# Applying Wv in every iteration in place of folding it into the GRU weights

## The edit

The fold of Wv into the input gate weights goes away. Wv is transposed on TensorE, scaled and kept as four more units, and in each iteration four V units act on the update and their result `vs` (split in two halves, in the buffer `cx`) feeds the input gates. Gate units are now split straight from the loaded weights: 12 of Wh, 4 of Wv, 12 of Wi, in tile groups 4 to 10 of iteration 1. The prologue loads and computes in another order, the ring has eight buffers, and the tail has several moves.

```diff
-GATE_UNITS = 6 * C
+GATE_UNITS = 7 * C
-WRING = 7
+WRING = 8
+GATE_FIRST = 4
+H_AT, V_AT, I_AT = (4, 14, 20, 26), 7, (11, 17, 23, 29)
...
@@ loads (SP)
+            load_qk(wqk_in, slice(0, C // 2))
+            sp.dma_start(sm[:, :], small).then_inc(small_in, 16)
+            sp.dma_start(x_s, x[0].rearrange("(t p) d -> p t d", p=P)).then_inc(x_in, 16)
+            load_qk(wqk_rest_in, slice(C // 2, C))
...
             for j in range(RING):
                 load_ctx(0, j)
+            sp.dma_start(wv_s, wv.rearrange("(c p) e -> p c e", p=P)).then_inc(wv_in, 16)
+            sp.dma_start(wh_s, wh_u.rearrange("p a g c e -> p (a g c e)")).then_inc(wh_in, 16)
+            sp.dma_start(wiT, wi_t.rearrange("(c p) e -> p c e", p=P)).then_inc(wi_in, 16)
...
@@ prologue (PE): 12 of these go away
-            def gate_product(n):
-                c, gt = n // 3, n % 3
...
-                for k in range(C):
-                    ins = mm(ps[4 + n % 4][:, :], wv_s[:, k, c * P:(c + 1) * P], wiT[:, k, gt * D:(gt + 1) * D], k == 0, k == C - 1)
+            def turn_wv(f):
                 for c in range(C):
+                    ins = turn(ps[(1, 2, 3, 1)[f]][:, c * P:(c + 1) * P], wv_s[:, f, c * P:(c + 1) * P])
+                ins.then_inc(wv_turned, 1)
...
@@ first iteration (ACT)
+                    for n in range(2 * RING):
+                        full(n // RING, n % RING)
+                        if n < GATE_GROUPS:
+                            weight_square(n)
...
@@ gates (PE)
-                    unit_part(u0 + 3, B[0], qu, False, True, ready=updates_ready if a == 0 else None)
+                    unit_part(u0 + 2, B[2], hs, True, True)
+                    if a == 0:
+                        for f in range(C):
+                            unit_part(V_AT + f, ps[f], qu, True, True, ready=updates_ready if f == 0 else None)
+                    unit_part(i0, B[0], vs, False, True, ready=values_ready if a == 0 else None)
...
-                    unit_part(u0 + 4, B[3], qu, True, True)
-                    unit_part(u0 + 5, B[1], qu, False, True)
+                    unit_part(i0 + 1, B[3], vs, True, True)
+                    unit_part(i0 + 2, B[1], vs, False, True)
...
@@ the split of its result (ACT, then DVE)
+                for f in range(C):
+                    act.wait_ge(unit_used, it * UNITS + V_AT + f + 1)
+                    split_high(vs[:, 0, f], ps[f][:, :], 1 / S_W, slot_v_high)
...
+                for f in range(C):
+                    dve.wait_ge(slot_v_high, C * it + f + 1)
+                    dve.scalar_tensor_tensor(vs[:, 1, f], ps[f][:, :], 1 / S_W, vs[:, 0, f], ALU.mult, ALU.subtract).then_inc(slot_v_low, 1)
...
@@ tail: the attention maximum's halves move from DVE to POOL
-            def set_m(h):
-                nm = aw[:, 96 + 4 * (h % 2):100 + 4 * (h % 2)]
-                dve.wait_ge(s_max, 4 * h + 4)
-                step(dve.tensor_scalar(qm[:, h % 4, :, 0], nm, 1 / S_MAX, None, ALU.mult))
-                dve.scalar_tensor_tensor(qm[:, h % 4, :, 1], nm, 1 / S_MAX, qm[:, h % 4, :, 0], ALU.mult, ALU.subtract)\
-                    .then_inc(m_set, 1)
+            def set_m(h):
...
+                pool.tensor_scalar(qm32[:, h % 2], nm, 1 / S_MAX, None, ALU.mult).then_inc(m_step, 1)
...
+                pool.tensor_copy(qm[:, h % 4, :, 0], qm32[:, h % 2]).then_inc(m_step, 1)
...
+                pool.tensor_tensor(qm[:, h % 4, :, 1], qm32[:, h % 2], qm[:, h % 4, :, 0], ALU.subtract).then_inc(m_set, 1)
...
+            set_m(0)
+            set_m(1)
             for h in range(H):
+                if h + 2 < H:
+                    set_m(h + 2)
                 low_p(h)
...
@@ tail (PE)
-            busy(12, ps[0])
+            busy(8, ps[0])
...
                 st_product(h)
-                if h + 1 < H:
-                    turn_m(h + 1)
                 if h + 2 < H:
                     for k in range(3):
                         s_product(h + 2, k)
+                if h + 1 < H:
+                    turn_m(h + 1)
```

More of the change, by code:

```diff
@@ L147, in take @@
             return region(base, n)
-        w_all = take(GATE_UNITS * GU).rearrange("p (a g c e) -> p a g c e", a=C, g=6, c=C)
-        w_units = w_all.rearrange("p a g c e -> p (a g c e)")
         wiT = take(C * 3 * D).rearrange("p (c e) -> p c e", c=C)
+        wv_t = take(C * GU)
+        wh_s = take(3 * C * GU)
         wv_s = take(C * D).rearrange("p (c e) -> p c e", c=C)
@@ L329, in ahead, with gate_unit, unit_at @@
             return g + (j + k) // RING, (j + k) % RING
-        def gate_unit(g, j):
-            return w_units[:, bass.ds((g * GATE_LANES + j) * GU, GU)]
+        vs = cx[:, :, :].rearrange("p a d -> p (a d)").bitcast(F16).rearrange("p (a c t) -> p a c t", a=2, c=C)
+        def gate_unit(kind, g, j):
+            if kind == 2:
+                at = (g - GATE_FIRST - H_GROUPS - V_GROUPS) * D + j * P
+                return wiT[:, :, bass.ds(at, P)]
+            at = (g - GATE_FIRST - H_GROUPS * kind) * (GATE_LANES * GU) + j * GU
+            return (wh_s, wv_t)[kind][:, bass.ds(at, GU)].rearrange("p (c e) -> p c e", c=C)
+        GATE_SCALE = (aw[:, 125:126], aw[:, 124:125], aw[:, 126:127])
+        GATE_KINDS = ((0, GATE_FIRST, GATE_FIRST + H_GROUPS),
+                      (1, GATE_FIRST + H_GROUPS, GATE_FIRST + H_GROUPS + V_GROUPS),
+                      (2, GATE_FIRST + H_GROUPS + V_GROUPS, GATE_FIRST + GATE_GROUPS))
+        def unit_at(u):
+            if u < QK_UNITS:
+                return u
+            if V_AT <= u < V_AT + C:
+                return QK_UNITS + 3 * C + u - V_AT
+            for a in range(C):
+                if H_AT[a] <= u < H_AT[a] + 3:
+                    return QK_UNITS + 3 * a + u - H_AT[a]
+                if I_AT[a] <= u < I_AT[a] + 3:
+                    return QK_UNITS + 4 * C + C * (0, 2, 1)[u - I_AT[a]] + a
         def is_first(g):
@@ L412, in turn_all @@
                 turn_and_load(g, j)
-                if j < GATE_LANES:
-                    store_unit(g - 1, j)
+                store_unit(g - 1, j)
             for j in range(RING):
                 turn_and_load(0, j)
-            tiles(sp, turn_all, 1, GATE_GROUPS + 1)
-            tiles(sp, turn_and_load, GATE_GROUPS + 1, NG - 1)
+            tiles(sp, turn_and_load, 1, GATE_FIRST + 1)
+            tiles(sp, turn_all, GATE_FIRST + 1, GATE_FIRST + GATE_GROUPS + 1)
+            tiles(sp, turn_and_load, GATE_FIRST + GATE_GROUPS + 1, NG - 1)
             for j in range(RING):
@@ L440, in _ @@
             load_units(1, 0, QK_UNITS)
-            sp.wait_ge(part_low, NT)
+            tiles(sp, lambda g, j: load_pt(1, g, j), 0, 1)
+            sp.wait_ge(unit_used, UNITS)
             for first, last, k in PASSES:
@@ L444, in load_square @@
                     load_pt(1, g, j)
[L445 to L449, removed]
+                    sp.wait_ge(cx_sq, NT + g * RING + j - (2 * RING - 1))
+                    sp.dma_start(cx[:, j, :], tail_src(k, g - 1, j)).then_inc(cx_in[j], 16)
+                tiles(sp, load_square, first + 1, last + 1)
+            tiles(sp, lambda g, j: load_pt(1, g, j), PASSES[-1][1] + 1)
             load_units(1, QK_UNITS, UNITS)
@@ L465, in _ @@
             for g in range(HG):
-                sp.wait_ge(att_low, g + 1)
+                if g < HG - 1:
+                    sp.wait_ge(att_low, g + 1)
+                else:
+                    sp.wait_ge(last_att_low, 1)
                 sp.dma_start_transpose(att_t[:, g].rearrange("p i a t -> p (i a) t"),
@@ L516, in iteration @@
                         row_scale(0, j)
-                    pool.wait_ge(norm_in, 2)
-                    power(st[:, 17:18], st[:, 19:20], 1, pool_pow)
+                    power_at = GATE_FIRST - 1
                     def scale_ahead(g, j):
                         row_scale(*ahead(g, j, LEAD_S))
-                    tiles(pool, scale_ahead, 0, NG - 1)
+                    tiles(pool, scale_ahead, 0, power_at)
+                    pool.wait_ge(norm_in, 2)
+                    power(aw[:, 121:123], aw[:, 124:126], 2, pool_pow)
+                    tiles(pool, scale_ahead, power_at, NG - 1)
                 if it == 1:
@@ L531, in add_square @@
                                 .then_inc(cx_ms, 1)
-                        tiles(pool, add_square, first_g, last_g)
+                        tiles(pool, add_square, first_g + 1, last_g + 1)
                     pool.wait_ge(norm_in, 3)
@@ L652, in gate_high, with square_wqk, put_slots @@
-            def gate_high(g, j):
-                if is_first(g):
+            def square_wqk(c):
+                act.wait_ge(wqk_kept, c + 1)
+                act.activation(ah[:, c // 2, c % 2], wqk[:, c], ACT.Square, accum_out=aw[:, 104 + c:105 + c]).then_inc(wqk_sq, 1)
+            def put_slots(c):
+                act.wait_ge(x_turned, c + 1)
+                act.activation(h32[:, c], ps[4 + c][:, :], ACT.Copy).then_inc(slots_copied, 1)
+                act.wait_ge(slots_copied, c + 1)
```

(169 more changed lines are left out.)

222 lines of the change are left out of this document (92 added, 130 removed).

## The program it belongs to

```python
# slot attention over a context of 8192 rows, 3 iterations; d = 512, 512 slots
Pn = rmsnorm(P, input_norm_w)
k_proj = Pn @ Wk.T;  v_proj = Pn @ Wv.T
for _ in range(3):
    q = rmsnorm(slots, slot_norm_w) @ Wq.T
    attn = softmax((q @ k_proj.T) * scale, axis=slots)
    attn = attn / (attn.sum(axis=context) + EPS)
    updates = attn @ v_proj
    slots = gru_cell(updates, slots, gru_wi, gru_wh, gru_bi, gru_bh)   # gates r, z, n
x = x + slots
# then: self-attention with 16 heads and rotary embedding, then a mixture of 6 experts, both residual
```

## The kernel as it stood

| | before |
|---|---|
| median of 3 runs | 1533.92 us (1533.26 to 1534.64) |
| profiled execution: its time, its span | 1532.01 us, 1530.2 us |
| granted TensorE clock, mean | 0.991 |
| TensorE (PE) busy | 1482.5 us, 97% |
| VectorE (DVE) busy | 881.8 us, 58% |
| ScalarE (ACT) busy | 594.3 us, 39% |
| GpSimd (POOL) busy | 144.7 us, 9% |
| DMA over the span | 149.13 MB, mean 97 GB/s |

### Its profile

How to read it: one execution, slowest core, us unless ns; L and a number is a source line. 1 busy time by engine, 2 the same in 40 slices (tenths; PEclk the granted TensorE clock), 3 DMA queues, 4 the chain that set the end, 5 groups by cost and what they waited for, 6 DMA issues and landing times.

```text
span 1530.2 us, 23821 instructions
## 1 busy us (share of the span) xinstructions
PE 1482.5 (97%) x7383; PEld 688.9 (45%) x7383; DVE 881.8 (58%) x1901; ACT 594.3 (39%) x1129; POOL 144.7 (9%) x245
## 2 busy tenths in 40 slices
PE   9999999999999999999999999999999999887799
PEld 5444444444444444444444434444444444445443
DVE  2487887777535555555555356666665462668633
ACT  1855454444222444443322123444432321368421
POOL 0111111111000000000000000000000020344300
PEclk9999999999999999999999999999999999989989
DMA  8276666655334333321112323333321312000100
GB/s 317 78 184 185 190 192 167 154 155 148 113 96 97 110 97 97 109 89 55 48 49 75 103 76 96 99 103 101 103 89 49 95 42 76 1 1 9 22 1 28
DMA packets 150320, 149.13 MB, mean 97 GB/s; under 512 B 87680, under 2 KB 87936, under 8 KB 150272
## 3 DMA queue, kind: packets, MB, share of 16 engines
q1 hardware_dynamic: 150000, 147.46, 33.5%
q0 software_dynamic: 272, 1.05, 0.2%
HBM read 105.48 MB, written 25.17 MB: 85 GB/s over the span
## 4 chain that ended last, share of the span: by engine, by line
PE 84%; DVE 8%; ACT 3%; issue 2%; POOL 1%; DMA 0%; DVEq 0%; ACTq 0%; POOLq 0%
PE banks L1397 82%; DVE aw L1257 1%; PE banks L1631 1%; ACT qu L609 0%; POOL ea L583 0%; DVE ea L1053 0%; DVE ea L1142 0%; PE banks L1400 0%; ACT ea L645 0%; ACT ea L639 0%; DVE rb L1025 0%; ACT pn L633 0%; DVE h L1277 0%; DVE hs L893 0%; DVE qu L1139 0%
## 5 line engine op out<-in xcount | busy, mean ns | idle before, releaser
L1397 PE MATMUL banks<-qu,pt 128*128 128x512 f16 x2304 | 529.4, 379 | 5.9 <-DVE qu L1044 3.4
L1397 PE MATMUL banks<-ah,pn 128*128 128x512 f16 x2304 | 528.8, 379 | 2.4 <-DVE ah L1073 2.2
L1397 PEld LDWEIGHTS banks<-qu,pt 128*128 128x128 f16 x2304 | 224.6, 98 | 280.4 <-DVE ea L1053 5.4
L1397 PEld LDWEIGHTS banks<-ah,pn 128*128 (+1 forms) x2304 | 223.2, 98 | 280.1 <-issue 15.0
L689 ACT ACTIVATE ea<-banks,st 128x512 f32<-128x512 f32 x192 | 149.3, 777 | 506.7 <-DVE st L1063 506.7
L1073 DVE SCALAR_TENSOR_TENSOR ah<-ea,st,ah 128x512 f16<-128x512 f32 x192 | 144.3, 752 | 151.6 <-ACT ah L694 151.6
L1061 DVE TENSOR_REDUCE st<-banks 128x1 f32<-128x512 f32 x192 | 132.6, 691 | 109.2 <-PE banks L1397 109.2
L694 ACT ACTIVATE ah<-ea,st 128x512 f16<-128x512 f32 x192 | 138.6, 722 | 81.6 <-DVE st L1071 81.4
L1397 PE MATMUL banks<-pn 128*128 128x512 f16 (+1 forms) x608 | 164.9, 428 | 1.2 <-DMA pn<-in_wk 0.5
L1076 DVE SCALAR_TENSOR_TENSOR acc<-ea,st,acc 128x512 f32<-128x512 f32 x192 | 143.2, 746 | 0.0
L1397 PE MATMUL banks<-hs,wr 128*128 128x512 f16 x576 | 129.0, 379 | 0.2
(11 more groups left out here) (233 smaller groups left out, 1063.0 us busy)
## 6 DMA issues: line engine op xcount, KB each, us to landing
pt<-pt_scratch SPq DMA_DIRECT2D x128, 256.0 KB, 2.6
wr<-weight_units SPq DMA_DIRECT2D x84, 256.0 KB, 2.6
cx<-in_ctx SPq DMA_DIRECT2D x64, 256.0 KB, 2.9
pt_scratch<-pt SPq DMA_DIRECT2D x64, 256.0 KB, 2.9
weight_units<-wr SPq DMA_DIRECT2D x28, 256.0 KB, 3.0
cx<-in_wqkv_t SPq DMA_DIRECT2D x24, 256.0 KB, 2.8
cx<-in_w_t SPq DMA_DIRECT2D x24, 256.0 KB, 2.7
cx<-in_w SPq DMA_DIRECT2D x24, 256.0 KB, 2.7
```

The source lines that it names most:

```text
L1397: return pe.matmul(o, w, r, start=start, stop=stop, **kw)
```

## A guess before measuring

TensorE, busy 97% of the span, was taken to bound the kernel. V units +32.3, prologue -16, squares +2 and tail -1 gave about 17 us slower: 1550 us, 1540 to 1559 in 8 of 10 cases.

## Measured

Slower: a run takes 0.88% more time than it did.

The changed kernel takes 1547.03 us (median of 4 runs, 1546.15 to 1548.23) against 1533.62 us before (4 runs), ratio 1.0088 with a 95% interval of 1.0075 to 1.01: 13.4 us slower. Its profiled execution took 1546.4 us and has a span of 1544.6 us, 14.4 us over the 1530.2 us of before.

What follows compares the result with a forecast made beforehand.

Steps and rivals of the forecast that it cites:

- a forecast of 32.3: Three iterations: Wv as four units adds 144 matmuls of 0.224 us, 32.3 us with nothing overlapping and no added wait.
- What the prologue gives back: Prologue: dropping the fold frees about 42 us of TensorE, but loads hold the query units; 16 us saved.
- Two steps in between: Prologue: first query unit matmul near 39 us in place of 56.4, first update near 68 in place of 84.3.
- Squares in the first tiles: First tiles of iteration 1: squaring the gate weights now falls there, about 2 us lost.
- The tail without attention's heads: Tail: last gate without residual sums in its VectorE chain, fewer filler matmuls, V split earlier; 5 us saved.
- Attention's heads: Tail: attention maximum from two VectorE operations to three on GpSimd, some 0.3 us in 14 heads, 4 us lost.
- The forecast's case for the other side: Query units not queued behind gate weights, first update at 58 us, 26 saved; tail gives 8; 1532 us; faster 0.05.

## Review

### Why the prediction came out right, and where its terms were off

**The main cause** of the longer time is the four V units in every iteration. They add 4 x 12 = 48 matmuls to an iteration, and the trace has 10.36, 10.35 and 10.07 us more from the copy of the scaling factors, which opens the gates, to the first gate block of the three iterations, 30.8 us together, against a forecast of 32.3 (144 x 0.224). With 44 of the 48 left out alone the kernel took 1522.8 us in place of 1547.0. Nothing overlapped them, as forecast, and the split of V's result cost nothing visible: TensorE waits 0.21 us in that stretch, as it did before, and not for V. Of the 30.8 us the prologue gives 19.5 back, and the tail adds 2.3.

**What the prologue gives back.** Forecast: of 42 us of TensorE time for the fold only 16 come back, as the query units start behind the loads, at 39 us, and the first update (the first product with the context) at 68. Measured: 37.06 and 64.81 us, 19.5 us saved; the term was 3.5 us too small. The loads do hold the units, by 3.35 us: with the load of the input gate weights moved behind them alone, TensorE began them at 33.71. But the loads are not the only reason. In the kernel before, ScalarE was on the chain from 34 to 56 us, mostly with copies of the fold's products and squares of the gate weights. With three quarters of the fold's products left out there the time was 1532.9 us against 1533.3, and with most of the squaring of the gate weights left out as well 1526.2. Products and squares together are some 8 of the 19.5 us; the rest (the copies, the order of the prologue) was not taken apart.

Two steps in between were wrong. The forecast took 56.40 us for the first matmul of the query units in the kernel before; the trace has the last 16 fp32 products there and the units at 63.38. It then allowed 29 us from the units to the first update. The kernel before needs 20.9 for that and the changed one 27.75, for reasons that the forecast does not name, so that this fits is luck. One of these reasons is the clock. While TensorE waits for the units, 30 to 37 us, its granted clock is 0.50, the 1.2 GHz level, and it is 0.71 on average from 37 to 46 us, so the first 24 unit matmuls take 0.32 us each in place of 0.224, 2.3 us in all.

**Squares in the first tiles.** Forecast 2 us lost; measured 0.8 from the first update to the end of the tiles.

**The tail without attention's heads.** Forecast 5 us saved by the last gate block, fewer filler matmuls (which only keep TensorE busy) and an earlier split of V. Measured 10.6: 2.2 in the last gate blocks, 2.8 up to the third head, and 5.6 from the attention output to the end, which the forecast had no term for. There two router products went behind the first expert block, and one pause got five filler matmuls in place of two. TensorE's granted clock was 0.78 between the attention output and the router's first activation (1440.8 to 1464.0 us) in the kernel before and is 1.00 (1460.8 to 1478.4) now. Which of the two did it was not tried.

**Attention's heads.** The step was: three GpSimd operations in place of two on VectorE add 0.3 us in 14 heads, 4 us. The rows that it rests on give more, 3 x 0.309 - 0.471 = 0.46 us a head, 6.4 in all. Measured 12.9 us from the third head to the output, so this is the term that was most off, and with it the tail, forecast 1 us shorter, became 2.3 us longer. With the maximum back on VectorE alone the kernel takes 1535.85 us, 11.2 less. The longer chain itself is 0.79 us against 0.40, 5.5 us in 14 heads. Missed was that GpSimd has a second job in every head, the remainder of P (the low half of the attention weights), 1.64 us. It now starts behind the maximum, and TensorE's product of P and V, and then the turn (transpose) of the next maximum, wait for it. With the two in the other order the kernel took 1549.8 us; there the trace shows the remainder starting just ahead of VectorE's half of it and holding that up. How much of the 12.9 us is the longer chain, the late remainder, TensorE's new order beside them and the lower granted clock (0.85 over attention, 0.92 before) stays open.

**Together**: forecast +32.3 - 16 + 2 - 1, measured +30.8 - 19.5 + 0.8 + 2.3 (-10.6 + 12.9) by the spans, 14.4 us. The V units were foreseen in cause and size. That the rest sums so well is luck: attention cost 8.9 us more than forecast, while the prologue, the squares and the rest of the tail together came out 10.3 us better (3.5 + 1.2 + 5.6). The forecast's case for the other side was also added up wrongly: with the 2 us for the squares its terms give 1534 us, not 1532.

### What to carry to other kernels

Folding two weights once costs what the chain around it cannot hide, not what the matmuls add up to: here leaving out 36 of 48 fold products gave nothing. Applying the second weight each time costs its matmuls in full where TensorE is the bound, here 30.8 of 32.3 us. Price both from the stage's own marks, from one operation to the same one in the other trace. Moving a small operation from the engine on the chain to a less busy one is paid for where it meets the jobs that engine already has: look at what stands before and behind it in that engine's order, and at what it then runs beside.

### What was not expected of the hardware

VectorE's subtraction of two 128x512 operands in SBUF, one fp32 and one fp16, takes 0.692 us in every head of the kernel before, 1.125 and 0.847 us on average in the changed one (1395 to 1440 us), and 2.11 us where GpSimd's subtraction of 128x768 had begun 0.08 us earlier (with the remainder put ahead of the maximum on GpSimd). The other way round, where VectorE began first in the kernel before (1383.36 against 1383.63 us), it was GpSimd's that took 1.92 us in place of 1.64. The run with the maximum back on VectorE shows both: VectorE took 2.01 us where GpSimd had begun 0.18 us earlier (1407.33 against 1407.51 us), and GpSimd 1.79 to 1.97 us in the heads where VectorE was first by 0.2 to 0.4 us. So in these traces it is the one that begins second that waits.

The Trainium skill says on its page "SBUF — State Buffer", section "Who interferes with whom", that a VectorE instruction with two SBUF inputs contends with a GpSimd instruction that reads SBUF. It adds that issue order decides which of them blocks. The traces agree, with the durations above.
